# V of a later chunk in one unit of two PSUM banks, and the experts' second chunk turned among their first products

## The chip, the cores and the metric

The kernel runs on one core of one Trainium2 chip. The metric is device time in microseconds, as the median of several runs. A profiled execution gives the trace; its span goes from the first to the last instruction and is a little shorter than the time of the execution.

## The reference

One transformer layer in float32, for x of 4 x 2048 x 256: x + attention(layernorm(x)), then x + experts(layernorm(x)). Attention has 16 heads of 16, rotary angles, a causal mask. The experts are eight, of which a token keeps the two with the largest logits.

```python
q = (x @ Wq.T).reshape(b, n, H, HD).transpose(0, 2, 1, 3)     # k and v alike
q, k = _rope(q), _rope(k)
scores = jnp.einsum('bhqd,bhkd->bhqk', q, k) * SCALE + add_mask
out = jnp.einsum('bhqk,bhkd->bhqd', jax.nn.softmax(scores, axis=-1), v) @ Wo.T + bo

logits = cos_scores + route_scores                            # of normed x and of x
gates = _top_k_softmax(logits, TOP_K)
h = jax.nn.gelu(jnp.einsum('bsd,edh->bseh', x, w1) + b1, approximate=False)
out = jnp.einsum('bse,bsed->bsd', gates, jnp.einsum('bseh,ehd->bsed', h, w2) + b2)
```

## The kernel before

The 8192 tokens are 16 chunks of 512. There are three stages. The opening makes q, k and v of the first five chunks (`AHEAD`) and stores them to DRAM. The attention runs over 16 groups: a batch and four heads each. The experts run over 16 chunks, the first of them begun at the attention's end.

**Steps.** A group has 34 steps; step `at` of group `i` is called (i, at). A step takes one block of 128 keys against 512 queries of a chunk, in four heads. Its scores are two pairs of banks, and ScalarE takes the exp of each pair (L921, 128 x 1024), so a step has two exps. TensorE then multiplies V by the probabilities (L764, `outputs`). Steps on the diagonal are masked: GpSimd multiplies parts of both probability tiles by a triangle (L1001), and their outputs wait for it. In groups after the first these are the steps 0, 2, 6, 8, 10, 17, 19, 21, 23 and 25.

**The ring.** Banks 0 to 5 are three slots of two banks, used in turn by pairs of scores and by units (`ring_order`). Whoever takes a slot waits until what was in it three entries earlier has been read (`slot_free`). Banks 6 and 7 hold the outputs. In iteration n of its loop TensorE issues, in this order: the second pair of scores of step n+1, the outputs of step n-1, the unit of step n where there is one, and the first pair of scores of step n+2.

**Units.** Beside the steps of the groups 0 to 10, q, k and v of the chunks 5 to 15 are made, one chunk a group. A unit is one piece of that on TensorE, with what VectorE does on its result (`unit` in both programs; VectorE's increments of `unit_read` are the releases). There are eight for a chunk: kinds 0 and 1 transpose the normed x (four transposes each, L811) into one bank; kinds 2 to 5 are a half of q or k each (six matmuls of 512 columns, L679); kinds 6 and 7 are a half of V each, twelve matmuls of 256 columns (`v_rows`, L687) into one bank, copied out by VectorE (L1243). Their steps are in `UNITS_AT`, and for group 0 in `FIRST_UNITS_AT`. All sizes are set by hand; there is no planner. GpSimd rotates q at step 12 and k at step 27 (L979 to L988). VectorE takes the next chunk's statistics at 16 and norms it at 27. SyncE stores V at 31, behind the load of a later x at 29.

**Late units.** In the groups 12, 14 and 15 other units of the ring do pieces of the experts' beginning (`LATE_AT`). The last, T1 at (15, 29), turns the normed second chunk: eight transposes (`turned`, L1642) into both banks, and three passes of VectorE (`spread`, L1647 to L1651) make an exact copy, a high part and a low part.

**The experts' beginning.** `first_product(n, u, e)` is one expert's first matmul of chunk n, six matmuls of 512 columns into bank e % 2 (L1740). ScalarE follows with gelu and a cast (L1855, L1858, `hidden`), GpSimd with the low part (L1894). First product e waits for gelu e-2. The products 0 and 1 of chunk 0 are issued at the attention's end and the products 2 to 7 behind the last outputs. Then `body` begins: for each expert a second product of chunk n (twelve matmuls, L1773) and a first product of chunk n+1. For chunks from the third on the turning already sits in `body`, with `turned` on TensorE, two copies on ScalarE (`spread_out`, L1844 and L1845) and the low part on VectorE (`lows`, L1925), in banks 4 and 5.

Of the kernel before, what the change touches and what calls it, by code (L numbers as in the profile page):

```python
# [16 lines left out]
B, N, D = 4, 2048, 256  # L17
H, HD = 16, 16
# [4 lines left out]
TT = CH // P  # L23
KD = D // P
JH = 4
NG = H // JH
# [238 lines left out]
def step_order():  # L265
# [22 lines left out]
    for g in range(GROUPS):  # L288
# [5 lines left out]
        else:  # L294
# [7 lines left out]


Q, K, V = 2, 4, 6
UNITS = 8
FIRST_UNITS_AT = (4, 6, 9, 10, 15, 18, 22, 29)
UNITS_AT = (1, 4, 6, 9, 14, 17, 23, 29)
Q_ROTATED_AT, K_ROTATED_AT = 12, 27
STEPS = 34
MISSING = 2  # L310
LATER = NCH - AHEAD


LATE_AT = ((12, 3), (12, 5), (12, 27), (14, 14), (14, 27), (14, 29), (15, 4), (15, 9), (15, 12), (15, 20), (15, 22),
           (15, 29))
GRAM_Q, GRAM_K, LIMITS, ROUTE, P0A, P0B, T0, ROUTED0, BACK0, P1A, P1B, T1 = range(len(LATE_AT))


def unit_beside(n):
# [26 lines left out]
def attend(nc, ctx, kept, area, x, wqkv, cos, sin, head_mask, tri, causal, ident, ident_sb, bank, bounded, parts_dram, v_dram,  # L346
# [180 lines left out]
    with nc.Block() as block:  # L527
# [138 lines left out]
        def _(pe):  # L666
# [102 lines left out]
            def late_unit(kind, to):  # L769

                if kind in (GRAM_Q, GRAM_K):
                    pe.wait_ge(bound_loaded, 32)
                    of = slice((kind - GRAM_Q) * D, (kind - GRAM_Q + 1) * D)
                    for t in range(KD):
                        rows = slice(of.start + t * P, of.start + (t + 1) * P)
                        for k in range(KD):
                            mm = pe.matmul(to[:, 0, t * D:(t + 1) * D], w_bound[:, k, rows], w_bound[:, k, of],
                                           start=(k == 0), stop=(k == KD - 1))
                    mm.then_inc(gram_summed, 1)
                elif kind == LIMITS:  # L780
                    pe.wait_ge(gram_step, 3)
                    for j in range(3):
                        mm = pe.transpose(to[0:1, 0, j * P:(j + 1) * P], limits[:, j:j + 1], ident_sb[:])
                    mm.then_inc(limits_turned, 1)
                elif kind == ROUTE:
                    opens.route_turned(pe, to[:, 0, :])
                elif kind in (P0A, P0B):
                    opens.projected(pe, 0, 0, kind - P0A, to[:, 0, :])
                elif kind == T0:
                    opens.turned(pe, 0, 0, to)  # L790
                elif kind == ROUTED0:
                    opens.routed(pe, 0, 0, to[:, 0, :])
                elif kind == BACK0:
                    opens.scored_back(pe, 0, to[:, 0, :])
                elif kind in (P1A, P1B):
                    opens.projected(pe, 1, 1, kind - P1A, to[:, 0, :])
                else:
                    opens.turned(pe, 1, 1, to)

            def unit(j):  # L800

                i, kind = j // UNITS, j % UNITS
                to = unit_slot(j)
                slot_free(ring_at[False, j])
                if i >= LATER:
                    late_unit(j - LATER * UNITS, to)
                    return
                if kind < Q:
                    pe.wait_ge(f_xn_ready, i + 1)
                    for t in range(TT):  # L810
                        mm = pe.transpose(to[:, 0, t * P:(t + 1) * P], xn[0][:, t, kind * P:(kind + 1) * P], ident_sb[:])  # L811
                elif kind < V:
                    pe.wait_ge(unit_read, i * UNITS + Q)
                    mm = qk_column(to[:, 0, :], kind - Q, 0)
                else:
                    for t in range(2):
                        mm = v_rows(to[:, 0, t * D:(t + 1) * D], 2 * (kind - V) + t, 0)
                mm.then_inc(unit_summed, 1)

            scores(0)  # L820
# [218 lines left out]
        def _(dve):  # L1039
# [116 lines left out]
            def late_unit(kind, of):  # L1156

                if kind in (GRAM_Q, GRAM_K):
                    q = kind - GRAM_Q
                    dve.wait_ge(bound_loaded, 32)  # L1160
                    dve.wait_ge(gram_summed, q + 1)
                    nc.vector.tensor_tensor(gram[:, KD * q:KD * (q + 1)], of[:, 0, :].rearrange("p (t d) -> p t d", t=KD),
                                            head_sb[:].unsqueeze(1).to_broadcast([P, KD, D]), ALU.mult).then_inc(unit_read, 1)
                    if q == 1:
                        limited()
                elif kind == LIMITS:
                    bound(of[:, 0, :])
                elif kind == ROUTE:
                    opens.route_read(dve, of[:, 0, :], unit_read)
                elif kind in (P0A, P0B):  # L1170
                    opens.with_input(dve, 0, 0, kind - P0A, of[:, 0, :], unit_read)
                elif kind == T0:
                    opens.spread(dve, 0, 0, of, unit_read, LATER * UNITS + T0 + 1)
                elif kind == ROUTED0:
                    opens.scores_read(dve, 0, of[:, 0, :], unit_read)
                elif kind == BACK0:
                    opens.gate(dve, 0, 0, 2, of[:, 0, :])
                    opens.scored(dve, 0, unit_read)
                elif kind in (P1A, P1B):
                    opens.with_input(dve, 1, 1, kind - P1A, of[:, 0, :], unit_read)  # L1180
                else:
                    opens.spread(dve, 1, 1, of, unit_read, LATER * UNITS + T1 + 1)

            def opening(i, at):

# [29 lines left out]
            def unit(j):  # L1215

                i, kind = j // UNITS, j % UNITS
                of = unit_slot(j)
                if i >= LATER:
                    late_unit(j - LATER * UNITS, of)  # L1220
                    return
                dve.wait_ge(unit_summed, j + 1)
                if kind < Q:
                    nc.vector.tensor_copy(xnT[0][0][:, kind], of[:, 0, :]).then_inc(f_xnT_high, 1)  # L1224
                    dve.wait_ge(f_xnT_high, i * KD + kind + 1)
                    nc.vector.tensor_tensor(xnT[0][1][:, kind], of[:, 0, :], xnT[0][0][:, kind].bitcast(F32), ALU.subtract)\
                      .then_inc(unit_read, 1)
                elif kind < V:
                    q, t = (kind - Q) // KD, (kind - Q) % KD
                    c = (AHEAD + i) % NC  # L1230
                    if t == 0:
                        dve.wait_ge(f_rot_ready, 2 * i + q)
                    nc.vector.tensor_tensor(cosed[0][:, t], of[:, 0, :], cos_sb[:, c * CH:(c + 1) * CH], ALU.mult)  # L1233
                    nc.vector.tensor_tensor(sined[0][:, t], of[:, 0, :], sin_sb[:, c * CH:(c + 1) * CH], ALU.mult)\
                      .then_inc(unit_read, 1)
                else:
                    a = kind - V
                    if kind == V:
                        if i == 0:
                            dve.wait_ge(v_stored[0], 16 * ((AHEAD + 1) // 2 + 1))  # L1240
                        else:
                            dve.wait_ge(f_v_stored, 16 * i)
                    nc.vector.tensor_copy(v_sb[0][:, :, 2 * a:2 * a + 2, :, 0:HD],  # L1243
                                          of[:, 0, :].rearrange("p (t g j d) -> p g t j d", t=2, g=NG, j=JH)).then_inc(unit_read, 1)

            def normalise(z):

# [180 lines left out]
def experts(nc, ctx, chunks, weights, ident_sb, bank, out, areas):  # L1428
# [109 lines left out]
    def prepare_dve(dve):  # L1538
        nc.vector.memset(route[:], 0.0).then_inc(route_ready, 1)
        dve.sem_inc(xn_ready, LEAD)  # L1540
        dve.sem_inc(xnT_ready, LEAD)
        dve.sem_inc(y_added, LEAD * YB)
        dve.sem_inc(x2_ready, 2)
        dve.sem_inc(xnT_high_ready, 2)
        for u in range(2):
            dve.sem_inc(out_stored[u], 16)

# [97 lines left out]
    def spread(dve, n, u, of, read, count):  # L1645
        dve.wait_ge(xnT_summed, done(n))
        nc.vector.tensor_copy(xnT32[u][:], of).then_inc(read, 1)  # L1647
        dve.wait_ge(read, count)
        nc.vector.tensor_copy(xnT[u][0][:], xnT32[u][:]).then_inc(xnT_high_ready, 1)
        dve.wait_ge(xnT_high_ready, n + 3)  # L1650
        nc.vector.tensor_tensor(xnT[u][1][:], xnT32[u][:], xnT[u][0][:].bitcast(F32), ALU.subtract).then_inc(xnT_ready, 1)  # L1651

    def routed(pe, n, u, to):
# [111 lines left out]
    def tensor(pe, at, free):  # L1765
# [31 lines left out]
        if at == 0:  # L1797
            for e in range(2, E):
                first_product(pe, 0, 0, e)
            pe.wait_ge(*free)  # L1800
        else:
            for half_of in range(2):
# [32 lines left out]
    def scalar(act, at):  # L1835
# [24 lines left out]
        if at == 0:  # L1860
            for e in range(E):
                hidden(0, e)
        else:
            att_highs(at, at // 2, 0)
            att_highs(at + 1, at // 2, 1)
# [55 lines left out]
    def vector(dve, at):  # L1921
# [23 lines left out]
                                              acc[u][:, 2 * a:2 * a + 2], ALU.add)  # L1945
            ins.then_inc(y_added, 1)

        if at:
            for u in range(2):
                for stage in range(6):  # L1950
                    norm(dve, at + u, u, stage)
# [63 lines left out]
```

## Time and profile before

| | us |
|---|---|
| median of 3 runs | 1643.83 (1642.79 to 1644.79) |
| the profiled execution | 1644.18 |
| its span | 1642.4 |
| TensorE busy in the span | 1585.9 |
| ScalarE busy | 1309.0 |
| GpSimd busy | 799.1 |
| VectorE busy | 760.9 |
| granted TensorE clock, mean | 0.994 |

The first exp is at 70 us and the last at 1165 us, so the attention is two thirds of the span. A busy time adds up what is in flight; for TensorE, whose matmuls overlap, it is a poor measure. In a timeline a row is a run of like instructions: its start, the time to its last end, the count, and in brackets how long the engine stood idle before it and what ended that. "L744" are the scores, "L764" the outputs.

### The profile page before, as it was taken

What the parts mean: (1) busy time and instruction counts of PE and PEld (TensorE: products, weight loads), DVE (VectorE), ACT (ScalarE), POOL (GpSimd) and SP (SyncE); (2) the same over time, 40 slices, a digit from 0 to 9 for tenths busy, and PEclk for the clock granted to TensorE, in tenths of its full rate; (3) what the DMA queues carried; (4) which work ended last, traced back from release to release, by engine and by line L of the source; (5) the groups of instructions that cost most, each with busy time, mean ns of one, the idle gap of its engine ahead of it and who ended that gap; (6) DMA issues with size and microseconds to landing.
All of it is one profiled execution on the core that took longest, in us unless ns stands there. A gap on an engine that the chain in (4) does not pass through costs nothing. (4 is left out here: it accounts for less than half of the span.)

```text
span 1642.4 us, 32034 instructions
## 1 busy us (share of the span) xinstructions
PE 1585.9 (97%) x11815; PEld 856.4 (52%) x11815; DVE 760.9 (46%) x1788; ACT 1309.0 (80%) x1543; POOL 799.1 (49%) x644
## 2 busy tenths in 40 slices
PE   6899999999999999999999999999999999999998
PEld 5543433343333333333433333333588888888887
DVE  7532432334233333333211313133388787887887
ACT  6589999899898999989899999998755555465563
POOL 4653545446445464444542432435455655555552
PEclk9899999999999999999999999999999999999999
DMA  6996574746647366572847726610111212112100
GB/s 234 295 198 169 116 126 130 138 98 113 131 139 136 88 122 124 144 112 91 135 101 165 110 37 136 90 33 8 58 40 46 69 38 75 40 38 77 38 24 31
DMA packets 82749, 167.97 MB, mean 102 GB/s; under 512 B 10588, under 2 KB 39428, under 8 KB 74948
## 3 DMA queue, kind: packets, MB, share of 16 engines
q1 hardware_dynamic: 82628, 166.35, 45.1%
q8 instruction: 77, 1.26, 0.4%
q14 instruction: 44, 0.36, 0.1%
HBM read 99.20 MB, written 67.11 MB: 101 GB/s over the span
## 5 line engine op out<-in xcount | busy, mean ns | idle before, releaser
L921 ACT ACTIVATE b_probs<-bank 128x1024 f32<-128x1024 f32 x1088 | 1009.2, 1116 | 87.5 <-PE bank L744 85.0
L1001 POOL TENSOR_TENSOR b_probs<-b_probs,b_tri 128x512 f32<-128x512 f32 (+1 forms) x320 | 340.6, 1079 | 560.3 <-ACT b_probs L921 560.2
L764 PE MATMUL bank<-b_probs,b_v 128*32 128x512 f32 (+3 forms) x5120 | 582.8, 541 | 14.3 <-POOL b_probs L1001 10.5
L744 PE MATMUL bank<-b_q,b_k 48*128 48x512 f32 (+3 forms) x2560 | 434.7, 420 | 11.0 <-DMA b_v<-v_dram 6.9
L744 PEld LDWEIGHTS bank<-b_q,b_k 48*128 48x128 f32 x2560 | 204.4, 185 | 401.6 <-ACT b_probs L921 246.4
L1894 POOL TENSOR_TENSOR c_hid<-c_hid,c_hid 128x512 fp32r<-128x512 f32 x128 | 165.4, 1293 | 184.0 <-ACT c_hid L1858 183.4
L1855 ACT ACTIVATE c_hid<-bank,c_b 128x512 f32<-128x512 f32 x128 | 88.3, 690 | 187.8 <-PE bank L1740 184.9
L1936 DVE SCALAR_TENSOR_TENSOR c_acc<-bank,c_gates,c_acc 128x256 f32<-128x256 f32 x448 | 191.7, 474 | 68.4 <-PE bank L1773 68.0
L764 PEld LDWEIGHTS bank<-b_probs,b_v 128*32 128x32 f32 x5120 | 110.7, 108 | 203.7 <-issue 149.6
L1251 DVE STREAM_TRANSPOSE b_o<-bank 128x512 f32<-128x512 f32 x64 | 45.9, 717 | 353.5 <-PE bank L764 353.5
L1773 PE MATMUL bank<-c_w,c_hid 128*128 128x256 f32 x1536 | 209.5, 285 | 0.1
L1740 PE MATMUL bank<-c_xnT,c_w 128*128 128x512 f32 x768 | 201.5, 399 | 5.6 <-DVE c_xnT L1925 4.7
L1773 PEld LDWEIGHTS bank<-c_w,c_hid 128*128 128x128 f32 x1536 | 195.1, 188 | 11.2 <-issue 3.0
L1740 PEld LDWEIGHTS bank<-c_xnT,c_w 128*128 128x128 f32 x768 | 135.4, 188 | 33.7 <-issue 9.0
L1233 DVE TENSOR_TENSOR a_cosed<-bank,cos_sb 128x512 f32<-128x512 f32 x44 | 30.4, 692 | 179.8 <-PE bank L679 179.8
L679 PE MATMUL bank<-a_xnT,a_w 128*128 128x512 f32 x384 | 104.2, 412 | 2.4 <-issue 2.4
L679 PEld LDWEIGHTS bank<-a_xnT,a_w 128*128 128x128 f32 x384 | 69.2, 191 | 45.9 <-ACT b_probs L921 29.7
L1858 ACT CAST c_hid<-c_hid 128x512 fp32r<-128x512 f32 x128 | 79.5, 621 | 4.1
L1224 DVE CAST a_xnT<-bank 128x512 fp32r<-128x512 f32 x22 | 15.2, 692 | 112.8 <-PE bank L811 112.8
L687 PEld LDWEIGHTS bank<-a_w,a_xnT 128*128 128x128 f32 x384 | 47.7, 190 | 18.2 <-ACT b_probs L921 17.8
L988 POOL TENSOR_TENSOR a_parts<-a_rot,a_parts 128x1024 fp32r<-128x1024 f32 x22 | 53.2, 2416 | 1.8
L1262 DVE STREAM_TRANSPOSE b_on<-b_o 128x512 f32<-128x512 f32 x64 | 45.5, 712 | 16.0 <-DMA att_dram<-b_on 13.9
(140 smaller groups left out, 1153.1 us busy)
## 6 DMA issues: line engine op xcount, KB each, us to landing
parts_dram<-a_parts SPq DMA_DIRECT2D x64, 512.0 KB, 7.9
b_q<-parts_dram SPq DMA_DIRECT2D x90, 256.0 KB, 8.6
b_k<-parts_dram SPq DMA_DIRECT2D x90, 256.0 KB, 18.8
v_dram<-a_v SPq DMA_DIRECT2D x16, 1024.0 KB, 5.0
b_v<-v_dram SPq DMA_DIRECT2D x15, 1024.0 KB, 24.8
a_x<-x SPq DMA_DIRECT2D x16, 512.0 KB, 3.9
att_dram<-b_on SPq DMA_DIRECT2D x256, 32.0 KB, 1.7
c_att_sb<-att_dram SPq DMA_DIRECT2D x16, 512.0 KB, 4.5
```

The costliest lines, as they stand in the source:

```text
L679: mm = pe.matmul(to, w[a][:, k, t * P:(t + 1) * P], xnT[u][z][:, k, :], start=(k + i == 0), stop=(k == KD - 1 and i == 2))
L744: mm = pe.matmul(scores_slot(m)[:, side, part.columns], k_sb[g % 2][of, pair, part.keys], q_sb[g % 2][of, pair, part.tokens], start=True, ...
L764: mm = pe.matmul(bank[2 * HD * j:2 * HD * (j + 1), 6 + half[chunk], part.queries], v_heads[g % 2][:, part.kb, j, :], probs[(2 * n + j // 2 ...
L921: nc.scalar.activation(probs[m % PB][:], scores_slot(m), ACT.Exp, scale=1.0 / HD).then_inc(probs_ready, 1)
L988: nc.gpsimd.tensor_tensor(parts[0][q][:, 1], rot[0][0][:], parts[0][q][:, 0].bitcast(F32), ALU.subtract).then_inc(f_part_low, 1)
L1001: nc.gpsimd.tensor_tensor(of, of, tri_sb[:].unsqueeze(2).to_broadcast([P, 2, len(steps[n].masked), P]), ALU.mult).then_inc(probs_masked, 1)
L1740: mm = pe.matmul(bank[:, e % 2, :], w1_sb[a][:, k, e, :], xnT[u][z][:, k, :], start=(k + i == 0), stop=(k == KD - 1 and i == 2))
L1773: mm = pe.matmul(bank[:, Y_BANKS[m % 3], (t % 2) * D:(t % 2 + 1) * D], hid[a][:, e, t * P:(t + 1) * P], w2_sb[z][:, e, :], start=(i == 0), ...
L1855: nc.scalar.activation(hid32[e % HB][:], bank[:, e % 2, :], ACT.Gelu, bias=b1_sb[:, e:e + 1])\
L1858: nc.scalar.copy(hid[0][:, e, :], hid32[e % HB][:]).then_inc(hid_high, 1)
L1894: nc.gpsimd.tensor_tensor(hid[1][:, e, :], hid32[e % HB][:], hid[0][:, e, :].bitcast(F32), ALU.subtract).then_inc(hid_ready, 1)
L1936: ins = nc.vector.scalar_tensor_tensor(out=acc[u][:, t], in0=bank[:, Y_BANKS[m % 3], (t % 2) * D:(t % 2 + 1) * D], scalar=gates[u][:, t, e ...
```

## The change

V of a later chunk becomes one unit: 24 matmuls into both banks of its slot, then two copies by VectorE, of which the second releases the slot. It stands at step 25, where the two halves stood at 23 and 29 (at 22 and 29 in group 0). T1 leaves the ring. The second chunk is turned between the first products of the experts 4 and 5 of chunk 0; ScalarE makes its two copies behind gelu and cast of expert 4, and VectorE the low part ahead of `body`. `xnT_high_ready` is counted accordingly. The ring has twelve entries fewer, a multiple of its three slots, so the last pair of scores keeps its slot.

```diff
-UNITS = 8
-FIRST_UNITS_AT = (4, 6, 9, 10, 15, 18, 22, 29)
-UNITS_AT = (1, 4, 6, 9, 14, 17, 23, 29)
+UNITS = 7
+FIRST_UNITS_AT = (4, 6, 9, 10, 15, 18, 25)
+UNITS_AT = (1, 4, 6, 9, 14, 17, 25)
...
-LATE_AT = ((12, 3), (12, 5), (12, 27), (14, 14), (14, 27), (14, 29), (15, 4), (15, 9), (15, 12), (15, 20), (15, 22),
-           (15, 29))
-GRAM_Q, GRAM_K, LIMITS, ROUTE, P0A, P0B, T0, ROUTED0, BACK0, P1A, P1B, T1 = range(len(LATE_AT))
+LATE_AT = ((12, 3), (12, 5), (12, 27), (14, 14), (14, 27), (14, 29), (15, 4), (15, 9), (15, 12), (15, 20), (15, 22))
+GRAM_Q, GRAM_K, LIMITS, ROUTE, P0A, P0B, T0, ROUTED0, BACK0, P1A, P1B = range(len(LATE_AT))
...
                 else:
-                    for t in range(2):
-                        mm = v_rows(to[:, 0, t * D:(t + 1) * D], 2 * (kind - V) + t, 0)
+                    for t in range(TT):
+                        mm = v_rows(to[:, t // 2, t % 2 * D:(t % 2 + 1) * D], t, 0)
                 mm.then_inc(unit_summed, 1)
...
-                    a = kind - V
-                    if kind == V:
-                        if i == 0:
-                            dve.wait_ge(v_stored[0], 16 * ((AHEAD + 1) // 2 + 1))
-                        else:
-                            dve.wait_ge(f_v_stored, 16 * i)
-                    nc.vector.tensor_copy(v_sb[0][:, :, 2 * a:2 * a + 2, :, 0:HD],
-                                          of[:, 0, :].rearrange("p (t g j d) -> p g t j d", t=2, g=NG, j=JH)).then_inc(unit_read, 1)
+                    if i == 0:
+                        dve.wait_ge(v_stored[0], 16 * ((AHEAD + 1) // 2 + 1))
+                    else:
+                        dve.wait_ge(f_v_stored, 16 * i)
+                    for a in range(2):
+                        ins = nc.vector.tensor_copy(v_sb[0][:, :, 2 * a:2 * a + 2, :, 0:HD],
+                                                    of[:, a, :].rearrange("p (t g j d) -> p g t j d", t=2, g=NG, j=JH))
+                    ins.then_inc(unit_read, 1)
...
         if at == 0:
             for e in range(2, E):
                 first_product(pe, 0, 0, e)
+                if e == 4:
+                    turned(pe, 1, 1, bank[:, 4:6, :])
...
         if at == 0:
             for e in range(E):
                 hidden(0, e)
+                if e == 4:
+                    spread_out(1, 1)
...
-        if at:
+        if at == 0:
+            lows(1, 1)
+        else:
```

## Rows read from the trace of the kernel before

**Rows 1.** The page, part 1: busy us (share) and instructions.

```profile
...
PE 1585.9 (97%) x11815; PEld 856.4 (52%) x11815; DVE 760.9 (46%) x1788; ACT 1309.0 (80%) x1543; POOL 799.1 (49%) x644
```

**Rows 2.** Timeline, ScalarE, steps 15 to 34: start us, us, what, [idle before].

```profile
...
318.75 11.11 ACT L921 ACTIVATE b_probs<-bank 128x1024 f32<-128x1024 f32 x12 [0.96 <-PE bank L744]
330.75 11.11 ACT L921 ACTIVATE b_probs<-bank 128x1024 f32<-128x1024 f32 x12 [0.88 <-PE bank L744]
342.75 8.36 ACT L921 ACTIVATE b_probs<-bank 128x1024 f32<-128x1024 f32 x9 [0.90 <-PE bank L744]
```

**Rows 3.** Timeline, all engines, around the V unit at 23 of group 3.

```profile
...
326.00 3.87 ACT L921 ACTIVATE b_probs<-bank 128x1024 f32<-128x1024 f32 x4
...
327.18 2.56 POOL L1001 TENSOR_TENSOR b_probs<-b_probs,b_tri 128x512 f32<-128x512 f32 x2 [2.01 <-ACT b_probs L921]
...
328.59 1.68 PE L687 MATMUL bank<-a_w,a_xnT 128*128 128x256 f32 x12
...
330.20 0.79 PE L744 MATMUL bank<-b_q,b_k 48*128 48x384 f32 x8
330.31 0.69 DVE L1243 COPY a_v<-bank 128x512 f32<-128x512 f32 x1 [4.11 <-PE bank L687]
```

**Rows 4.** Timeline, ScalarE, group 0 around its V unit at 22.

```profile
...
111.06 7.44 ACT L921 ACTIVATE b_probs<-bank 128x1024 f32<-128x1024 f32 x8 [0.97 <-PE bank L744]
119.75 12.94 ACT L921 ACTIVATE b_probs<-bank 128x1024 f32<-128x1024 f32 x14 [1.25 <-PE bank L744]
```

**Rows 5.** Timeline (TensorE, opening) and the view of line 687: min/median/max ns.

```profile
...
23.05 3.04 PE L687 MATMUL bank<-a_w,a_xnT 128*128 128x256 f32 x24
...
L687 PE MATMUL bank<-a_w,a_xnT x384: 274/283/388, 23.1 to 830.0; 128*128 128x256 f32 x192
```

**Rows 6.** Timeline, group 11 (no units), steps 23 to 26.

```profile
...
879.51 2.55 POOL L1001 TENSOR_TENSOR b_probs<-b_probs,b_tri 128x512 f32<-128x512 f32 x2 [2.02 <-ACT b_probs L921]
...
882.11 1.07 PE L764 MATMUL bank<-b_probs,b_v 128*32 128x256 f32 x16 [0.29 <-POOL b_probs L1001]
...
883.11 0.74 PE L744 MATMUL bank<-b_q,b_k 48*128 48x512 f32 x4
...
883.78 1.06 PE L764 MATMUL bank<-b_probs,b_v 128*32 128x512 f32 x8
```

**Rows 7.** Timeline, around the V unit at 29 of group 3: scores behind it.

```profile
...
342.21 0.73 PE L744 MATMUL bank<-b_q,b_k 48*128 48x512 f32 x4
...
343.86 0.73 PE L744 MATMUL bank<-b_q,b_k 48*128 48x512 f32 x4
```

**Rows 8.** Timeline, ScalarE, behind the unit at 1 of group 3.

```profile
...
286.13 3.77 ACT L921 ACTIVATE b_probs<-bank 128x1024 f32<-128x1024 f32 x4 [0.18 <-PE bank L744]
```

**Rows 9.** Timeline, ScalarE, around T1 at (15, 29).

```profile
...
1152.20 3.77 ACT L921 ACTIVATE b_probs<-bank 128x1024 f32<-128x1024 f32 x4 [0.83 <-PE bank L744]
1156.55 9.28 ACT L921 ACTIVATE b_probs<-bank 128x1024 f32<-128x1024 f32 x10 [0.58 <-PE bank L744]
```

**Rows 10.** Timelines of TensorE, ScalarE and VectorE, the experts' beginning.

```profile
...
1170.71 8.63 PE L1740 MATMUL bank<-c_xnT,c_w 128*128 128x512 f32 x36 [0.90 <-ACT c_hid L1855]
1179.18 1.58 PE L1773 MATMUL bank<-c_w,c_hid 128*128 128x256 f32 x12
...
1176.58 0.69 ACT L1855 ACTIVATE c_hid<-bank,c_b 128x512 f32<-128x512 f32 x1
...
1180.09 1.66 DVE L1936 SCALAR_TENSOR_TENSOR c_acc<-bank,c_gates,c_x 128x256 f32<-128x256 f32 x4 [8.00 <-PE bank L1773]
```

**Rows 11.** Timeline, ScalarE, the two copies in the expert loop.

```profile
...
1206.24 1.01 ACT L1844 CAST c_xnT<-bank 128x1024 fp32r<-128x1024 f32 x1 [0.27 <-PE bank L1642]
...
1208.05 0.70 ACT L1855 ACTIVATE c_hid<-bank,c_b 128x512 f32<-128x512 f32 x1
```

**Rows 12.** Windows: us, busy by engine, PEclk (granted clock), DMA, GB/s.

```profile
...
1146.00:1148.00 2.00, 0.51 (x8) 0.29 (x12) 0.00 (x0) 1.68 (x2) 1.44 (x2) 1.00 0.00 0
1148.00:1151.60 3.60, 3.60 (x28) 0.83 (x16) 2.78 (x7) 1.94 (x2) 0.00 (x0) 0.55 0.02 5
```

More of the change, by code:

```diff
@@ L794, in late_unit @@
                     opens.scored_back(pe, 0, to[:, 0, :])
-                elif kind in (P1A, P1B):
+                else:
                     opens.projected(pe, 1, 1, kind - P1A, to[:, 0, :])
-                else:
-                    opens.turned(pe, 1, 1, to)
             def unit(j):
@@ L1178, in late_unit @@
                     opens.scored(dve, 0, unit_read)
-                elif kind in (P1A, P1B):
+                else:
                     opens.with_input(dve, 1, 1, kind - P1A, of[:, 0, :], unit_read)
-                else:
-                    opens.spread(dve, 1, 1, of, unit_read, LATER * UNITS + T1 + 1)
             def opening(i, at):
@@ L1236, in unit @@
                 else:
-                    a = kind - V
-                    if kind == V:
-                        if i == 0:
-                            dve.wait_ge(v_stored[0], 16 * ((AHEAD + 1) // 2 + 1))
-                        else:
-                            dve.wait_ge(f_v_stored, 16 * i)
-                    nc.vector.tensor_copy(v_sb[0][:, :, 2 * a:2 * a + 2, :, 0:HD],
-                                          of[:, 0, :].rearrange("p (t g j d) -> p g t j d", t=2, g=NG, j=JH)).then_inc(unit_read, 1)
+                    if i == 0:
+                        dve.wait_ge(v_stored[0], 16 * ((AHEAD + 1) // 2 + 1))
+                    else:
+                        dve.wait_ge(f_v_stored, 16 * i)
[3 more added lines that the diff above has]
+                    ins.then_inc(unit_read, 1)
             def normalise(z):
@@ L1543, in prepare_dve @@
         dve.sem_inc(x2_ready, 2)
-        dve.sem_inc(xnT_high_ready, 2)
+        dve.sem_inc(xnT_high_ready, 1)
         for u in range(2):
@@ L1649, in spread @@
         nc.vector.tensor_copy(xnT[u][0][:], xnT32[u][:]).then_inc(xnT_high_ready, 1)
-        dve.wait_ge(xnT_high_ready, n + 3)
+        dve.wait_ge(xnT_high_ready, n + 2)
         nc.vector.tensor_tensor(xnT[u][1][:], xnT32[u][:], xnT[u][0][:].bitcast(F32), ALU.subtract).then_inc(xnT_ready, 1)
@@ L1946, in add @@
             ins.then_inc(y_added, 1)
-        if at:
+        if at == 0:
+            lows(1, 1)
+        else:
             for u in range(2):
```

## The prediction

> **What bounds the kernel now.** I read the page first: TensorE has the most busy time, but matmuls overlap, so a high share proves nothing [rows 1]. The exps (L921) decide where the time goes, so the next view is ScalarE's timeline through one attention group. There it stands as long bursts of exps that touch, cut by short holes, each ended by "PE bank L744": a new pair of scores came late [rows 2]. The fourth view, all engines around one hole, says why: the hole is behind a unit [rows 3].
>
> The pitch of exps first. A burst starts at 318.75, and the exp at 326.00 is its ninth: 7.25/8 = 0.905 us. So a step (two exps) takes 1.81 us while ScalarE is fed. The attention is ScalarE's wherever there is no unit, and a unit costs what it adds to this raster. From the burst's start at 318.75 to 330.75 there are 12 exps: 12.00 - 12 x 0.905 = **1.14 us**, the price of the V unit at 23. From 330.75 to 342.75 again 12 exps: 1.14 us, the V unit at 29 [rows 2]. Ten of the eleven groups with units repeat this. In group 0 the V unit at 22 costs more: 119.75 - 111.06 - 8 x 0.905 = 1.45 us [rows 4]. I read that as a lead for what a masked step does (below).
>
> What is inside 1.14: TensorE works in order: a pair of scores, the outputs of the step before, the unit, the next pair. The unit runs from 328.59, the next scores start at 330.20, 1.61 later [rows 3]. So 1.61 us of TensorE cost 1.14 on the raster. The other 0.47 is cover: before a unit TensorE stands at the limit that the three slots of PSUM allow and ScalarE has scores in store. That cover is granted **once per unit**, however long the unit is. This is the heart of the forecast.
>
> **V in one unit.** Removed: two units of 12 matmuls, price 2 x 1.14 = 2.28 a group. Added: one of 24, at 25. The projections before the attention have the same 24 matmuls in one run of 3.04 us; one matmul lasts 0.283, so (3.04 - 0.28)/23 = 0.120 start to start [rows 5]. By that the second dozen is 12 x 0.120 = 1.44. The run of 12 in the attention lasts 1.68 [rows 3]; by its difference to 3.04 it is 1.36. I take 1.41, between the two; the ends are 1.3 and 1.44.
>
> The Trainium skill bears on this price: "TensorE: Matmul & The Clock Gate", section "Wait — 56ns, not 53.3ns?", gives N/2.4 GHz plus 2.5 ns between warm back-to-back matmuls, 109 ns for 256 columns. By that rule the second dozen would be an estimated 1.31 us and the total 1.1 us lower; the trace does not agree (120 ns), and the rows are used.
>
> Next the place. Without a unit at 23 the masks of step 23 (two products on GpSimd, 327.18 + 2.56 = 329.74) are on TensorE's way: they end at 329.74 whatever happens to V, since exps up to 24 keep their times. What then follows can be read in group 11, which has no units: masks end 879.51 + 2.55 = 882.06, outputs start 882.11, next scores 1.00 later, next outputs 0.67 later [rows 6]. Put on the group of rows 3: outputs of 23 at 329.80, scores 330.80, outputs of 24 at 331.47, and 1.00 later, at 332.47, the V unit. It holds TensorE 1.61 + 1.41 = 3.02, scores at 335.49, and the exp 0.54 behind them (342.21 to 342.75, [rows 2, 7]): 336.03. On the raster this exp, 16 after 318.75, was due at 333.23. Price of the merged unit: **2.80 us**, being 1.14 + 1.41 + 0.25 for the late masks. Against 2.28 that is +0.52 a group, +5.2 for ten. That a V unit behind a late mask costs more is what group 0 shows with 1.45 [rows 4]; there the merge replaces 1.45 + 1.14 by 2.80, +0.2.
>
> Does the slot come free in time? VectorE starts 0.11 behind the next scores and now makes two copies of 0.69 [rows 3]. Ready at 335.49 + 0.11 + 1.38 = 336.98; the pair that takes the slot is issued 1.65 behind the first scores (342.21 to 343.86 [rows 7]), at 337.14. Hidden, with 0.16 to spare. If this cover were gone, each group paid what is lacking. Nothing else waits: GpSimd's K rotation at 27 needs only K units; VectorE's next duties (normalising chunk 0, the next layer norm at 27) move by the unit's own delay; SyncE's store of V at 31 sits behind the x load, which waits for that layer norm.
>
> **A slower drift.** An exp's length grows along a burst: the nine from 342.75 fill 8.36, so the ninth lasts 8.36 - 8 x 0.905 = 1.12; the four from 326.00 fill 3.87, so the last, twelfth of its burst, lasts 1.16. Starts come every 0.905, ends 0.012 later each time, until a hole resets it [rows 2, 3]. TensorE's slots wait for ends. From the merged unit to the unit at 1 of the next group there are eight exps more than from the unit at 29, so scores there come 0.10 later, and that place is already without cover: it leaves a hole of 0.18 ahead of 286.13 [rows 8]. Ten such places, and the first hole of group 11: 11 x 0.10 = +1.1. Ends: 0 and 1.3.
>
> **The second chunk's turn.** Removed from (15, 29): eight transposes. Their price on the raster is 1156.55 - 1152.20 - 4 x 0.905 = 0.73 [rows 9]; 0.05 of drift comes back. Gain 0.7. The three VectorE passes behind them were beside other work; VectorE idles 8.00 us there [rows 10]. Added among the first products of chunk 0: on TensorE the transposes (run of 1.09 before, some 0.85 net of overlap), on ScalarE two copies between gelu 4 and gelu 5. The same pair in the expert loop takes 1206.24 to 1208.05, 1.81 [rows 11]. Which is on the path? Before, six first products took 1179.18 - 1170.71 = 8.47, 1.41 each, TensorE without a hole, and ScalarE almost as full (a gelu and a cast). The last product waits for gelu 5, which starts at 1176.58 and lasts 0.69 [rows 10]. With the copies ahead it starts at 1178.37 and ends at 1179.06, the product starts some 0.1 later, at 1179.15, instead of 1179.18 - 1.41 = 1177.77: **+1.4**. So ScalarE, not the transposes, prices it; bounds 0.85 and 1.85. The low part on VectorE (at most twice the 0.69 of a 512-column pass, [rows 3]) is done by 1180, and the second chunk's first product is not issued before 1182, behind the last first product and twelve matmuls more. The expert loop behind it is TensorE's, so the shift stays. Net +0.7.
>
> **The sum.** 5.2 + 0.2 + 1.1 + 0.7 = +7.2 us. The profiled execution took 1644.18 (span 1642.4), so 1651.4 for a profiled one; the median of the runs is 0.35 lower, which gives **1651.0 us**.
>
> One unknown beside it: in the last group the granted clock is 0.55 from 1148.0 to 1151.6 (mostly the lower level, 1.2 GHz), after TensorE had been busy 0.51 of 2 us [rows 12]. All before it moves by some 6 us. If the clock stays at 2.4 GHz there, up to 1 us comes back; if it falls elsewhere as well, 1 us goes. I leave it at 0 with both ends.
>
> **Rivals.**
> 1. The late masks and the drift are absorbed; a merged unit costs 1.14 + 1.41 = 2.55. For it: 2.80 leans on a chain of four steps copied from another group. Against: group 0's 1.45. Then 10 x 0.27 + 0 + 0.7 = +3.4: 1647.2.
> 2. The slot comes free late, since 0.16 of spare is thin: two copies in a row and 16 masked matmuls between. Against: the same VectorE pair of passes in K units overlaps. At 0.3 a group it adds 3.3: 1654.3.
> 3. Faster: units hold one of three slots, and one fewer per group leaves ScalarE one more pair of scores in store, worth an exp (0.905) at each merged unit: 10 x (2.55 - 0.905 - 2.28) + 0.7 = -5.7: 1638.1. It decides from a saving of 0.34 a group on. For it: scores behind a unit do wait for a younger exp than otherwise. Against: in the rows the unit starts as soon as the outputs before it are issued, so TensorE's own length and not the slot makes the hole.
> 4. The change to V does nothing on the time (the merged unit finds 0.3 us more cover from the eight steps since the last unit): +0.7, 1644.5.
>
> **How the numbers follow.** Forecast 0.60, its own range 1649 to 1653.5 (second dozen -1.1 to +0.3, drift -1.1 to +0.2, the turn -0.5 to +0.4, clock -1 to +1). Rival 1 0.19, rival 2 0.10, rival 3 0.05, rival 4 0.06. For eight in ten the range reaches from 1646.5 to 1654.5. A measurement of this kernel tells 0.2%, 3.3 us: slower means above 1647.1. The forecast and rival 2 are slower, of rival 1 about half: 0.80. Within 0.2%: the other half of rival 1, rival 4 and the low tail: 0.15. Faster 0.05.
>
> **What would show it.** In the changed kernel's ScalarE timeline: between the hole behind the unit at 17 and the one behind the merged unit 16 exps, 14.48 + 2.80 = 17.3 us apart, the hole itself 2.5 to 2.6 (rival 1: 17.0; rival 3: 16.1). Two holes of a group become one, and the group is 0.6 longer. L687 in runs of 24, some 3.1 long, starting 0.3 later against ScalarE's raster than a unit behind plain steps. Two copies (L1243's successor) that end before the scores that need the slot; a wait "DVE a_v" in front of late scores would be rival 2. The hole at the end of the last group gone and 0.7 shorter there; gelu 5 1.8 later than its neighbour's raster, second products 1.4 later after the last exp. I am wrong if the distance between those two holes is under 16.8, or if the sum of the second half differs: the time from the last exp to the end should grow by 1.4 only.

## The result: 14 us slower, twice the forecast

The changed kernel took 1657.88 us (median; 1657.82 to 1658.40), the kernel before 1643.62: ratio 1.0085, 95% interval 1.0073 to 1.0097. The forecast was 1651.0 with a range to 1654.5. The direction was right; the size was not, and the time lies outside the range.

The two profiled executions have spans of 1642.4 and 1656.0 us. Cut at the starts of exps, the 13.6 us lie as follows. A group is 34 steps here. Group 0 has 32, counted from the start of its fourth exp; the three exps before that take 2.7 us in both kernels and stand in no row.

| stretch | before | after | difference | forecast |
|---|---|---|---|---|
| to the first exp | 70.03 | 69.76 | -0.27 | 0 |
| group 0 | 68.99 | 74.82 | **+5.83** | +0.2 |
| groups 1 to 10 together | 697.15 | 703.32 | +6.17 | +6.2 |
| groups 11 to 14 | 255.61 | 255.70 | +0.09 | +0.1 |
| group 15 | 70.20 | 70.75 | **+0.55** | -0.7 |
| last exp to the end | 477.67 | 478.94 | +1.27 | +1.4 |

So the two changed pieces cost what was forecast where nothing else was in play, and two places missed: group 0, and the last group. The page after, part 1 (columns as in [rows 1]), shows none of it. TensorE has more busy time, in part because half-clocked matmuls take longer: it is 1588.5 in experiment 5 below, where the two low stretches are absent.

```profile
PE 1594.5 (96%) x11815; PEld 858.0 (52%) x11815; DVE 747.4 (45%) x1786; ACT 1309.8 (79%) x1545; POOL 797.3 (48%) x644
```

**Group 3, ScalarE**, the stretch of [rows 2]:

```profile
325.62 14.78 ACT L918 ACTIVATE b_probs<-bank 128x1024 f32<-128x1024 f32 x16 [0.95 <-PE bank L743]
342.89 17.52 ACT L918 ACTIVATE b_probs<-bank 128x1024 f32<-128x1024 f32 x19 [2.50 <-PE bank L743]
```

One burst of 16 exps ends at the merged unit, where there were two bursts of 12, each ending at half of V. 342.89 - 325.62 = 17.27, less 16 x 0.905: 2.79 over the raster; 17.3 and 2.80 were forecast. All engines around that unit, as in [rows 3] and [rows 7]:

```profile
336.64 1.07 PE L763 MATMUL bank<-b_probs,b_v 128*32 128x256 f32 x16 [0.28 <-POOL b_probs L998]
...
337.64 0.73 PE L743 MATMUL bank<-b_q,b_k 48*128 48x512 f32 x4
...
338.31 1.07 PE L763 MATMUL bank<-b_probs,b_v 128*32 128x512 f32 x8
339.30 3.12 PE L686 MATMUL bank<-a_w,a_xnT 128*128 128x256 f32 x24
...
342.35 0.73 PE L743 MATMUL bank<-b_q,b_k 48*128 48x512 f32 x4
342.46 1.29 DVE L1237 COPY a_v<-bank 128x512 f32<-128x512 f32 x2 [9.39 <-PE bank L686]
...
344.02 0.73 PE L743 MATMUL bank<-b_q,b_k 48*128 48x512 f32 x4
```

The outputs of step 23 start behind a wait of 0.28 us for the masks: these are in TensorE's way, as forecast. The unit holds TensorE from 339.30 to 342.35, 3.05 against a forecast 3.02. The two copies end at 343.75, and the scores for that slot start at 344.02: hidden with 0.27 to spare (0.16 was forecast). The slot coming free late, rival 2, did not happen in the groups 1 to 10.

**Group 0, VectorE and ScalarE.** Here it did, by 4.5 us:

```profile
129.31 0.71 DVE L1257 STREAM_TRANSPOSE b_on<-b_o 128x512 f32<-128x512 f32 x1 [7.27 <-DMA att_dram<-b_on]
129.94 1.25 DVE L1237 COPY a_v<-bank 128x512 f32<-128x512 f32 x2
...
131.25 1.22 PE L743 MATMUL bank<-b_q,b_k 48*128 48x512 f32 x4 [4.46 <-DVE a_v L1237]
```

```profile
125.61 1.94 ACT L918 ACTIVATE b_probs<-bank 128x1024 f32<-128x1024 f32 x2 [2.53 <-PE bank L743]
132.09 1.94 ACT L918 ACTIVATE b_probs<-bank 128x1024 f32<-128x1024 f32 x2 [4.54 <-PE bank L743]
135.10 1.94 ACT L918 ACTIVATE b_probs<-bank 128x1024 f32<-128x1024 f32 x2 [1.08 <-PE bank L743]
137.33 5.60 ACT L918 ACTIVATE b_probs<-bank 128x1024 f32<-128x1024 f32 x6 [0.29 <-PE bank L743]
```

The V matmuls are done at 125, but VectorE takes its work in the order of its program, and ahead of the copies it normalises the third finished chunk (issued at step 24). Its last pass must not overwrite a tile that is still being stored, and that store lands at 129.2. The copies end at 131.2, and TensorE stands still 4.46 us for the slot. The granted clock falls while it stands and is low (0.50) from 129.4 to 136.2. The hole of 1.08 at 135.10 is that: scores that take 0.73 elsewhere take 1.22. Over the raster of 0.905 the stall costs 132.09 - 125.61 - 1.81 = 4.67, then 1.20 and 0.42 more at the low clock: 6.3 us. That group 0 grew by 5.8 only is chance: the low clock that every execution has at the first exps ended 9.9 us behind the first exp in the trace before and 8.5 behind it here, and the hole at the unit at 4 was 0.6 shorter for it.

The same wait is in the trace before, and does no harm in that execution, because the halves of V stand at 22 and 29, one on each side of it:

```profile
119.32 0.69 DVE L1243 COPY a_v<-bank 128x512 f32<-128x512 f32 x1 [7.41 <-PE bank L687]
...
130.27 0.71 DVE L1262 STREAM_TRANSPOSE b_on<-b_o 128x512 f32<-128x512 f32 x1 [6.14 <-DMA att_dram<-b_on]
130.91 1.34 DVE L1128 TENSOR_SCALAR a_xn<-a_x,f_mv,f_rstd 128x256 f32<-128x256 f32 x4
133.16 0.69 DVE L1243 COPY a_v<-bank 128x512 f32<-128x512 f32 x1 [0.90 <-PE bank L687]
```

The second half has little to spare. In experiment 3, with the halves of group 0 at the same steps, VectorE's wait ended 1.8 us later, at 132.03, and the copy behind it was late (V's copy is L1252 there):

```profile
132.03 0.71 DVE L1272 STREAM_TRANSPOSE b_on<-b_o 128x512 f32<-128x512 f32 x1 [9.13 <-DMA att_dram<-b_on]
...
134.66 0.73 PE L749 MATMUL bank<-b_q,b_k 48*128 48x512 f32 x4 [1.14 <-DVE a_v L1252]
```

In the first run of experiment 6 the same scores waited 0.58. So this wait can cost some 1 us with the halves at their old steps too.

Why the store is late. First the view of its line in the trace before (all such stores), then the DMA view of 95 to 135 us (count, size, median us from issue to landing):

```profile
DMA to landing us min/median/max: 1.5/1.7/22.3
```

```profile
b_v<-v_dram SPq DMA_DIRECT2D x1, 1024.0 KB, 23.4
...
att_dram<-b_on SPq DMA_DIRECT2D x12, 32.0 KB, 21.5
```

A store of 32 KB usually lands in 1.7 us (the median of all 256). The twelve of this stretch are issued right behind the loads of the second group's heads (4 MB) and take 21.5. The Trainium skill says in "DMA: Bandwidth & Descriptors", section "Queues, rings and completion order", that each DMA engine takes a queue's descriptors in ring order; the rows, 21.5 us against 1.7, fit that. No run moved those loads, so this last link is read and not tested.

**The last group, ScalarE and the windows**, as in [rows 9] and [rows 12]. The first window is that of group 0:

```profile
1161.07 1.94 ACT L918 ACTIVATE b_probs<-bank 128x1024 f32<-128x1024 f32 x2 [1.65 <-PE bank L743]
1164.09 1.94 ACT L918 ACTIVATE b_probs<-bank 128x1024 f32<-128x1024 f32 x2 [1.08 <-PE bank L743]
1167.10 8.36 ACT L918 ACTIVATE b_probs<-bank 128x1024 f32<-128x1024 f32 x9 [1.07 <-PE bank L743]
```

```profile
129.40:136.20 6.80, 4.95 (x20) 1.40 (x24) 3.08 (x7) 3.04 (x4) 0.00 (x0) 0.50 0.42 135
...
1160.20:1167.10 6.90, 6.90 (x32) 1.90 (x28) 3.45 (x9) 3.88 (x4) 0.00 (x0) 0.51 0.08 21
```

The hole of the turning unit is gone, as forecast. But the granted clock stands at 1.2 GHz for 6.9 us where it stood there for 3.4 before, which leaves two holes of 1.1 us (at 1164.09 and 1167.10) in place of one of 0.83 (at 1152.20 in [rows 9]).

**The experts' beginning**, TensorE and ScalarE, as in [rows 10]:

```profile
1187.36 1.03 PE L1637 MATMUL bank<-ident_sb,c_xn 128*128 128x128 f32 x8
1188.15 3.05 PE L1735 MATMUL bank<-c_xnT,c_w 128*128 128x512 f32 x12
1191.46 1.62 PE L1735 MATMUL bank<-c_xnT,c_w 128*128 128x512 f32 x6 [0.26 <-ACT c_hid L1852]
1192.93 1.58 PE L1768 MATMUL bank<-c_w,c_hid 128*128 128x256 f32 x12
...
1188.81 1.01 ACT L1841 CAST c_xnT<-bank 128x1024 fp32r<-128x1024 f32 x1
...
1190.62 0.70 ACT L1852 ACTIVATE c_hid<-bank,c_b 128x512 f32<-128x512 f32 x1
```

The two copies start at 1188.81, gelu 5 follows at 1190.62, and the last first product waits for it, as forecast. From the first gelu (1169.88 before, 1182.26 after) to the second products (1179.18, 1192.93) it is 1.37 us more.

### The profile page after: what moved, and what is told of

Same layout as the page of the kernel before. It is cut to its first block and busy times, and to the rows that moved or that the text cites. A ratio compares the mean times of both kernels' runs of the same rounds, so it can differ in the third digit from the quotient of the medians.

```text
span 1656.0 us, 32034 instructions
## 1 busy us (share of the span) xinstructions
PE 1594.5 (96%) x11815; PEld 858.0 (52%) x11815; DVE 747.4 (45%) x1786; ACT 1309.8 (79%) x1545; POOL 797.3 (48%) x644
## 5 line engine op out<-in xcount | busy, mean ns | idle before, releaser
L743 PE MATMUL bank<-b_q,b_k 48*128 48x512 f32 (+3 forms) x2560 | 442.8, 424 | 14.5 <-DMA b_v<-v_dram 5.5
L1935 DVE SCALAR_TENSOR_TENSOR c_acc<-bank,c_gates,c_acc 128x256 f32<-128x256 f32 x448 | 191.7, 474 | 67.7 <-PE bank L1768 67.7
L1237 DVE COPY a_v<-bank 128x512 f32<-128x512 f32 x22 | 14.1, 684 | 93.9 <-PE bank L686 93.9
```

What stands on the lines that cost most here:

```text
L743: mm = pe.matmul(scores_slot(m)[:, side, part.columns], k_sb[g % 2][of, pair, part.keys], q_sb[g % 2][of, pair, part.tokens], start=True, ...
L1935: ins = nc.vector.scalar_tensor_tensor(out=acc[u][:, t], in0=bank[:, Y_BANKS[m % 3], (t % 2) * D:(t % 2 + 1) * D], scalar=gates[u][:, t, e ...
```

## The experiments

The first four separate the places and the two halves of the change. Each edit is against the changed kernel unless it says otherwise. Group lengths are from the profiled execution of each run. The times of the kernel before were 1644.27 us (experiments 1 to 4), 1644.56 (5 to 8) and 1644.37 (9, 10 and the repetition of 6); each ratio is to the kernel before of its own set.

**1. Group 0's unit ahead of the wait.**

```diff
-FIRST_UNITS_AT = (4, 6, 9, 10, 15, 18, 25)
+FIRST_UNITS_AT = (4, 6, 9, 10, 15, 18, 22)
```

> The changed kernel with the merged V unit of group 0 at step 22 in place of 25; all else as changed. Theory: in group 0 the two V copies stand behind VectorE's normalising of a finished chunk (issued at step 24), which waits for the store of an earlier chunk until about 129 us; at 22 they stand ahead of it. Then group 0 shrinks from 74.8 to some 69.2 us (unit behind a late mask: 1.45 + 1.41 = 2.86 over the raster), no hole of 4.5 us, no fall of the granted clock near 130 us, total about 1652.2. Rival: the stall belongs to the merged unit itself (two banks, first V store) and moves with it: total stays near 1657.9.

Measured: 1651.43 us, ratio to the kernel before 1.0043 (1.0027 to 1.0060). Group 0 takes 68.27, the clock near 130 us stays at 2.4 GHz, and the unit's price is 119.89 - 109.74 - 8 x 0.905 = 2.91:

```profile
109.74 7.44 ACT L918 ACTIVATE b_probs<-bank 128x1024 f32<-128x1024 f32 x8 [0.96 <-PE bank L743]
119.89 11.11 ACT L918 ACTIVATE b_probs<-bank 128x1024 f32<-128x1024 f32 x12 [2.70 <-PE bank L743]
```

The stall does not move with the unit; the rival falls. By the medians it was worth 6.5 us (1657.88 - 1651.43).

**2. All merged units at 29.** Both tables end in 29 in place of 25.

> The changed kernel with every merged V unit at step 29, among unmasked steps. Theory: of the price 2.79 at 25, 0.25 is TensorE's lateness behind the masks of step 23; at 29 a unit costs 1.14 + 1.41 = 2.55, and the four steps fewer to the next unit give back 0.05 to 0.1 of drift. Groups 1 to 10 take 70.0 instead of 70.33, group 0 does not stall; total about 1649. Rival: the place does not matter and only the stall of group 0 goes: groups stay at 70.3, total 1652.

Measured: 1648.92, 1.0025 (1.0013 to 1.0038). Group 0 takes 67.96. Groups 1 to 10 take 70.17, between the two expectations, and the price is 342.85 - 318.41 - 24 x 0.905 = 2.72:

```profile
318.41 22.11 ACT L918 ACTIVATE b_probs<-bank 128x1024 f32<-128x1024 f32 x24 [0.98 <-PE bank L743]
342.85 7.44 ACT L918 ACTIVATE b_probs<-bank 128x1024 f32<-128x1024 f32 x8 [2.34 <-PE bank L743]
```

I had forgotten the drift of my own forecast: in a burst of 24 exps the last ones are 1.3 us long (one at 337.40 ends at 338.68), and the scores before the unit wait for such an end. So leaving the masks gains less than 0.25, as the drift at 29 is 0.16 larger than before the V unit at 29 of old. The place explains 0.16 of the 0.62 a group. This run takes the masks away and adds drift at once, so it does not price the masks alone.

**3. V merged, the turn in the ring.** From the kernel before; V merged at 25 in the groups 2 to 10, halves in 0 and 1, T1 kept. Of the edit only the number of V units for each group and the matmuls are shown; the table of steps and the copies follow it.

```diff
+V_UNITS = (2, 2, 1, 1, 1, 1, 1, 1, 1, 1, 1)
...
-                    for t in range(2):
-                        mm = v_rows(to[:, 0, t * D:(t + 1) * D], 2 * (kind - V) + t, 0)
+                    count = TT // V_UNITS[i]
+                    for s in range(count):
+                        mm = v_rows(to[:, s // 2, s % 2 * D:(s % 2 + 1) * D], (kind - V) * count + s, 0)
```

> The kernel before with V merged at 25 in groups 2 to 10 only, the halves kept in groups 0 and 1, and the second chunk turned in the ring at (15, 29) as before. Theory: nine groups 0.62 longer each, +5.6, no stall in group 0, the tail behind the last exp as before: 1649.2. Rival: the merge alone costs little and the loss comes from the turn: under 1646.

Measured: 1649.43, 1.0036 (1.0024 to 1.0049): +5.2 in the medians. Groups 1 to 10 are 5.6 longer in sum. Group 0 was not free of the store wait, as shown above: it cost 1.0 us there. The tail is 477.60, that of the kernel before. The last group took 71.5 in the profiled execution with the clock low for 6.8 us, although nothing in that group differs from the kernel before.

**4. The turn nearly alone.** As 3, but from the changed kernel, merged only in groups 9 and 10.

> The changed kernel with halves of V kept in groups 0 to 8 and merged only in groups 9 and 10 (the ring's length must stay a multiple of three), the second chunk turned among the first products. Theory: 2 x 0.62 for the two groups, -0.7 in the last group for the unit gone, +1.4 behind the last exp: +1.9, 1645.5, and up to 1.4 more if the granted clock stays low longer in the last group as it did in the changed kernel. Rival: the turn costs what is left of the 14 us: over 1650.

Measured: 1644.91, 1.0016 (1.0004 to 1.0027). Groups 1 to 10 are 1.2 longer in sum (2 x 0.62), the last group 69.27 (0.9 less, at 3.4 us of low clock in both), the tail 479.02 (+1.35). The turn by itself is worth +0.4 us (1.35 less 0.93): the rival falls.

**5. The order on VectorE alone.**

```diff
-                if n - 1 in finished_at:
+                if n - 1 in finished_at and finished_at[n - 1] != 2:
                     normalise(finished_at[n - 1])
...
+                if (i, at) == (0, 25):
+                    normalise(2)
```

> The changed kernel, where only VectorE's order in group 0 is changed: the normalising of the third finished chunk is issued behind the two V copies of step 25 and not ahead of them. Every unit stays in its place. Theory (the copies queue behind that chunk's wait for a store): group 0 takes some 68.5 instead of 74.8, total near 1652. Rival (the scores, the slot or the DMA stall there for another reason): 1658 stays.

Measured: 1650.57, 1.0040 (1.0028 to 1.0052), group 0 67.66:

```profile
125.02 1.29 DVE L1237 COPY a_v<-bank 128x512 f32<-128x512 f32 x2 [14.16 <-PE bank L686]
...
132.57 0.71 DVE L1257 STREAM_TRANSPOSE b_on<-b_o 128x512 f32<-128x512 f32 x1 [4.90 <-DMA att_dram<-b_on]
```

The store is late here too and VectorE waits 4.90 for it, but behind the copies. So it was the order on VectorE: 7.3 us by the medians (1657.88 - 1650.57), in a kernel with the same units at the same steps. In this execution, moreover, the clock did not fall in the last group at all, and that group took 68.03.

**6. The wait that lowers the clock in the last group.** The kernel before, with one number changed:

```diff
                 if i == GROUPS - 1:
...
-                    if at == 24:
+                    if at == 26:
                         opens.roots(pool, 1)
```

> The kernel before, where GpSimd takes the second chunk's roots in the last group at step 26 instead of 24, so behind the masks of step 25. Theory: TensorE's 2 us of waiting there goes and with it the fall of the granted clock to 1.2 GHz near 1148 us; the last group falls from 70.2 (3.4 us low) or 71.5 (6.8 us low) to some 67.3, total 1641.3. Rival: the clock falls there whatever TensorE does, or the layer norm comes late and the turning unit at 29 waits: the last group stays over 69.

Measured: 1640.43, ratio 0.9976 (0.9967 to 0.9986); in a repetition 1642.00, 0.9981 (0.9971 to 0.9991). The last group takes 67.07, and 67.06 again. GpSimd before and in this run:

```profile
1142.96 1.02 POOL L1599 TENSOR_TENSOR c_rstd<-c_var_eps,c_minus_half 128x4 f32<-128x4 f32 x1 [2.29 <-DVE c_var_eps L1622]
1143.95 1.01 POOL L1600 TENSOR_TENSOR c_root<-c_sq,c_half 128x4 f32<-128x4 f32 x1
1144.93 2.51 POOL L1001 TENSOR_TENSOR b_probs<-b_probs,b_tri 128x512 f32<-128x512 f32 x2
```

```profile
1142.13 2.53 POOL L1001 TENSOR_TENSOR b_probs<-b_probs,b_tri 128x512 f32<-128x512 f32 x2 [2.52 <-ACT b_probs L921]
1144.61 1.03 POOL L1599 TENSOR_TENSOR c_rstd<-c_var_eps,c_minus_half 128x4 f32<-128x4 f32 x1
```

Before, the roots wait for VectorE and the masks of step 25 queue behind them, so TensorE waits 2 us. With the masks first it does not, and neither profiled execution of this version shows a low clock there. This version beats both kernels. The wait itself is 1.5 us of the gain: experiments 5 and 10 differ by it at no low clock in either, 68.03 and 66.49 for the last group. The expectation of the repetition was:

> The kernel before with the second chunk's roots at step 26, once more, as the mate of the next two. Theory: as measured, 4 us under the kernel before, 1640.4, the last group 67.1 and no fall of the granted clock there. Rival: it was luck of the clock: the last group at 68.5 or more.

**7. Who pays for the turn.** VectorE makes the three passes of `spread`, ScalarE none.

```diff
                 hidden(0, e)
-                if e == 4:
-                    spread_out(1, 1)
...
-            lows(1, 1)
+            spread(dve, 1, 1, bank[:, 4:6, :], turned_read, 1)
```

> The changed kernel, where VectorE makes the three passes on the turned second chunk (as it did in the ring) in place of ScalarE's two copies and VectorE's one; the transposes stay behind first product 4. Theory: of the +1.4 behind the last exp, ScalarE's 1.8 us set it and the transposes alone would cost 0.85: the tail (last exp to the end) falls from 478.9 to 478.4, total 0.5 less. Rival: the transposes on TensorE are the price: the tail stays at 478.9.

Measured: 1656.59, 1.0080 (1.0063 to 1.0096), tail 478.51, 0.43 less. TensorE now runs through:

```profile
1186.16 1.04 PE L1638 MATMUL bank<-ident_sb,c_xn 128*128 128x128 f32 x8
1186.95 4.45 PE L1736 MATMUL bank<-c_xnT,c_w 128*128 128x512 f32 x18
1191.24 1.59 PE L1769 MATMUL bank<-c_w,c_hid 128*128 128x256 f32 x12
```

So 0.85 of the turn is TensorE's and 0.4 to 0.5 ScalarE's.

**8. V in quarters.** Four units of six matmuls, at 20, 23, 26 and 29 (`V_UNITS` of experiment 3 with 4 for every group).

> The changed kernel with V in four units of six matmuls (20, 23, 26, 29; in group 0 20, 22, 29, 31) in place of one of 24. Theory (each unit is granted 0.47 us of cover, whatever its length): a quarter holds TensorE 0.2 + 6 x 0.118 = 0.9 and costs 0.44, four cost 1.75 against 2.28 for halves and 2.8 for one; groups 1 to 10 take 69.2, group 0 some 67.3, total about 1646 with the turn's +1.4 and the clock's share, so still near the kernel before. Rival (a unit costs mainly by taking one of three slots): four cost more than two, groups over 70.3, total over 1652.

Measured: 1652.49, 1.0052 (1.0035 to 1.0068), groups 1 to 10 at 70.58. Four quarters cost more than one unit of 24, against the theory. ScalarE in group 3:

```profile
319.08 5.61 ACT L924 ACTIVATE b_probs<-bank 128x1024 f32<-128x1024 f32 x6 [0.95 <-PE bank L748]
325.24 1.94 ACT L924 ACTIVATE b_probs<-bank 128x1024 f32<-128x1024 f32 x2 [0.55 <-PE bank L748]
327.44 3.77 ACT L924 ACTIVATE b_probs<-bank 128x1024 f32<-128x1024 f32 x4 [0.26 <-PE bank L748]
331.67 5.61 ACT L924 ACTIVATE b_probs<-bank 128x1024 f32<-128x1024 f32 x6 [0.45 <-PE bank L748]
337.81 5.69 ACT L924 ACTIVATE b_probs<-bank 128x1024 f32<-128x1024 f32 x6 [0.53 <-PE bank L748]
```

A quarter costs 0.58 to 0.8 (337.81 - 331.67 - 6 x 0.905 = 0.71), not 0.44, and the first has a second hole of 0.26 because its copy queues behind a normalising, with TensorE's scores waiting for the slot. The units are three steps apart. The traces show where the rest comes from. From a unit's first matmul to the exp behind it pass 1.45 us for 6 matmuls, 2.17 for 12 and 3.6 for 24, so 0.12 for each and 0.73 besides. The price is this less the lead, the time by which the unit starts before that exp is due on the raster. The halves of V six steps apart start with a lead of 1.02; the quarters with 0.73 to 0.86. At a lead of 1.02 a quarter would have cost 0.43, near the 0.44 of the theory. So the full cover is not granted to each unit: TensorE is ahead by a store of work, and the steps between refill it.

The run's own rival, that a unit costs mainly by the slot it takes, forecast this result as well (over 70.3 a group, over 1652 in total), and this run alone does not refute it. Two others speak against it: one merged unit takes fewer slots than two halves and costs more (2.79 against 2.28), and in experiment 9 the same number of units costs more when they stand closer.

**9. The same in one place.** The kernel before with the roots at 26, and the halves close together in groups 1 to 10:

```diff
-UNITS_AT = (1, 4, 6, 9, 14, 17, 23, 29)
+UNITS_AT = (1, 4, 6, 9, 14, 17, 23, 25)
```

> The kernel before with the roots at 26 and, in groups 1 to 10, the halves of V at 23 and 25 in place of 23 and 29. Theory (TensorE's cover is a store, refilled in the steps between units): the second half finds it half empty and costs 1.36 in place of 1.14; with 0.1 of drift a group takes 70.0 against 69.72 and 70.33 (merged), total +3 over its mate. Rival (cover is granted to each unit): 69.8 and +1.

Measured: 1644.31, 2.3 over its mate, the repetition of experiment 6 (1642.00). That lies between the two expectations, 3 and 1; the groups, at 70.07, decide for the store.

```profile
319.98 11.11 ACT L921 ACTIVATE b_probs<-bank 128x1024 f32<-128x1024 f32 x12 [0.96 <-PE bank L744]
331.99 3.78 ACT L921 ACTIVATE b_probs<-bank 128x1024 f32<-128x1024 f32 x4 [0.90 <-PE bank L744]
336.98 8.36 ACT L921 ACTIVATE b_probs<-bank 128x1024 f32<-128x1024 f32 x9 [1.21 <-PE bank L744]
```

The first half costs 331.99 - 319.98 - 12 x 0.905 = 1.15, the second 336.98 - 331.99 - 4 x 0.905 = 1.37. The 1.36 of the theory had been worked out with the chain of steps that the forecast used. A rival is late masks, since step 23 is masked and the second half stands at 25. The trace rules it out: the masks of step 23 end at 330.97 and its outputs start at 332.17, behind TensorE's own work. The lead of the second half is 0.80 us in place of 1.03.

**10. Both stalls away.** The edits of 5 and 6 on the changed kernel.

> The changed kernel without either stall: the third chunk normalised behind the V copies in group 0, and the second chunk's roots at step 26. Theory (what is left of the change is the forecast's sum): against the kernel before with roots at 26, +0.6 in each of ten groups, +0.1 in group 11, -0.56 in the last group, +1.35 in the tail: +7.0, total 1647.4. Rival (part of the loss is still unexplained): over 1650, or under 1645.

Measured: 1648.48, 1.0023 (1.0011 to 1.0036); 6.5 over its mate. Groups 1 to 10 703.27 against 697.37, the last group 66.49 against 67.06, the tail 479.11 against 477.58. Without the two stalls, the change costs its planned price within 1 us: 7.0 was expected here, 7.2 in the forecast.

## Why the prediction was right in part and wrong in its size

**Right.** The price of a merged unit (2.80 forecast, 2.79 measured) with its three terms. The second dozen costs its full length: from the unit's first matmul to the exp behind it 3.59 us in place of 2.16, so 1.43 for the forecast's 1.41. Cover is granted once where it was granted twice. The late start is 0.22 (a lead of 0.80 in place of 1.02) for 0.25. That it comes from the masks is read from the wait of 0.28 for them at 336.64; no run took away the masks alone. The drift: at the unit at 1 it was 0.08 for 0.10. The turn: ScalarE's copies, +1.4 forecast and +1.37 measured at that place. The ten groups together: +6.2 and +6.17. Rivals 1, 3 and 4 are out: no absorption, no extra cover.

**Wrong, 5.6 us in the two traces and 6.5 to 7.3 by the medians of experiments 1 and 5: "Nothing else waits", and group 0 priced like the rest.** This is the step that failed. The forecast listed what stands around the copies on VectorE but only as what they delay, not as what delays them, and it took group 3 as the model for group 0. In group 0 a normalising whose store wait lasts 6.14 us stands between the steps 23 and 29. Its row was in the trace before (130.27, above), and the list of waits held it as 13.9 us in two waits, this one and one of 7.7 at 896 us, in group 11, which has no units. It was rival 2 with another cause: the slot does come free late, for 4.5 us in one group rather than 0.3 in each. Experiments 1 and 5 show it.

**Wrong, about 1.3 us: the clock left at 0.** The term had a place and ends of 1 us each; the profiled execution of the changed kernel had it at +1.3. Over the executions the same wait of 2 us at (15, 26), for the masks of step 25, was followed by no low stretch (68.03 for the group, T1 gone), one of 3.4 us (69.3 to 69.5) or one of 6.8 us (70.7 to 70.75), so each 3.4 us costs 1.3 to 1.4. What decides among the three is open. That the wait is the cause is shown by experiments 6, 9 and 10: the four profiled executions without it have no low clock there, and of the nine with it eight have. The 1.3 belongs to the two traces, though. By the medians both kernels pay for this wait about alike, 2.1 us in the changed kernel (1650.57 in experiment 5, 1648.48 in 10) and 2.4 to 4.1 in the kernel before (experiment 6), so no part of the 14 us is shown to come from it.

**Imprecise:** "cover is granted once per unit, however long". It held for the case at hand, as the merged unit stands eight steps behind the last unit and the halves stood six apart, where the store is full again. Experiments 8 and 9 show the store.

The sum of the parts was made for one profiled execution of before. Between executions without the stall group 0 varies from 67.7 to 69.8, mostly at its step 4, beside the unit there (2.5 to 4.2 us for the step). The clock makes this: it is low (0.50) from the opening on until 6.6 to 12.2 us behind the first exp, and the later it rises, the longer the step. In the trace before, the outputs there take 1.93 us, in experiment 5 they take 1.06. The clock of the last group varies as well: beside the experiments, runs of the kernel before with a mean granted clock of 0.996 took 1640.0 to 1642.3 us, those with 0.991 to 0.995 took 1643.0 to 1649.3. So medians of the same kernel differ by 1 to 2 us.

## What to carry to other kernels

When an operation is moved, look at its new place in the queue of *every* engine that serves it, and for what stands ahead of it there, in each iteration and not in a typical one: the first group's stores stood behind the big loads in one DMA queue, and it had a wait that no other group with units had. A wait that costs nothing is a fact about the work around it; list such waits before moving anything across them. In this kernel, work in pieces beside a stream that another engine paces is cheapest where the pacing engine's store is full: two pieces six steps apart beat one piece as well as four.

## What the runs showed of the hardware that I had not expected

A store of 32 KB, 1.7 us in the median, took up to 22.3 us behind 4 MB of loads of the same queue. A stillness of TensorE of about 2 us at one and the same place was followed by 0, 3.4 or 6.8 us at 1.2 GHz. And exps that touch start every 0.905 us while their ends come 0.917 apart, from 1.03 us long to 1.3 in a burst of 24, so that whoever waits for an end waits longer the longer nothing went wrong.
